# Pairing heads across the two halves of TensorE's rows, and a copy moved from ScalarE to VectorE, in four attentions of one kernel

### What does this kernel compute?

```python
# block 0 (block 1: the same with a causal mask, no bo)
q = hidden_states @ Wq
k, v = jnp.split(hidden_states @ Wkv, 2, axis=-1)
scores = jnp.einsum('bid,bjd->bij', q, k) * scale      # per head, 64 wide
probs = jax.nn.softmax(scores, axis=2)
out = _batch_to_heads(jnp.einsum('bij,bjd->bid', probs, v), HEADS) @ Wo + bo
# block 3
Q, K, V = (proj(Wq, bq), proj(Wk, bk), proj(Wv, bv))   # 16 heads, 8 wide
attn = jax.nn.softmax(jnp.einsum('bhqd,bhkd->bhqk', Q, K) * scale, axis=-1)
out = jnp.einsum('bhqk,bhkd->bhqd', attn, V).transpose(0, 2, 1, 3).reshape(B, S, D)
return out @ Wo + bo
```

### What does the change do?

`head_at(j)` gives which head the j-th place of an item's order takes: with four heads of 32 rows (`shared` is 2) it is 0, 2, 1, 3, so that a pass holds heads 0 and 2, then 1 and 3; with two heads it is 0, 1 as before. `scores` takes rows and queries by it, `weigh` the columns of the values and the rows of the output. The rest of the work of a place goes by j. With two heads, no bias and no rotary (a0, a1) the copy of the heads from PSUM goes to DVE, behind the maxima and ahead of the normalisations; in the others it stays on ACT.

```diff
@@ -375,6 +375,12 @@
 
             return (p * heads + j) % 2
 
+        def head_at(j):
+
+            return j % 2 * shared + j // 2 if shared > 1 else j
+
+        heads_on_dve = heads == 2 and not biased and not rotary
+
         with nc.Block() as block:
             @block.sync
             def _(sp):
@@ -479,10 +485,11 @@
                     if not first and heads > 1:
                         pe.wait_ge(max_ready if masked else exp_done, item_b * heads + j - 1)
                     bank = scores_p[buffer(p, j)]
-                    rows_of_head = slice(product_rows * (j // shared), product_rows * (j // shared + 1))
+                    head = head_at(j)
+                    rows_of_head = slice(product_rows * (head // shared), product_rows * (head // shared + 1))
                     for t in range(2):
                         k0, k1 = keys[t]
-                        queries = qk[p % 2][rows_of_head, tile_of(2 * (j % shared) + t)]
+                        queries = qk[p % 2][rows_of_head, tile_of(2 * (head % shared) + t)]
                         last = nc.tensor.matmul(bank[:, t * SEQ + k0:t * SEQ + k1], queries,
                                                 qk[p % 2][rows_of_head, keys_at + k0:keys_at + k1], start=True,
                                                 stop=True)
@@ -500,7 +507,7 @@
                         pe.wait_ge(v_ready, item_c + 1)
                         pe.wait_ge(added, item_c + 1)
                     pe.wait_ge(probs_t_ready, item_c * heads + j + 1)
-                    of_head = slice(hs * j, hs * (j + 1))
+                    of_head = slice(hs * head_at(j), hs * (head_at(j) + 1))
                     pt = probs_t[buffer(p, j)]
                     nc.tensor.matmul(out_p[of_head, 0:SEQ], v[p % 2][:, 0, of_head], pt[:, 0:SEQ], start=True, stop=False)
                     last = nc.tensor.matmul(out_p[of_head, late:SEQ], v[p % 2][:, 1, of_head], pt[:, SEQ:], start=False,
@@ -636,7 +643,7 @@
                             for j in pass_heads:
                                 copy_probs(k, p, j)
                         for j in pass_heads:
-                            if heads > 1 and j == heads - 1:
+                            if heads > 1 and j == heads - 1 and not heads_on_dve:
                                 copy_heads(k)
                             exps(k + 1, p + 1, j)
                     if heads == 1:
@@ -722,6 +729,10 @@
                         last = nc.vector.tensor_scalar(probs[p % 2][j][:, t, k0:k1], probs[p % 2][j][:, t, k0:k1],
                                                        inverse[:, j, t:t + 1], None, ALU.mult)
                     last.then_inc(probs_ready, 1)
+
+                def copy_heads(item_c):
+                    dve.wait_ge(heads_done, item_c + 1)
+                    nc.vector.tensor_copy(heads_t[:], out_p[:, 0:SEQ]).then_inc(heads_ready, 1)
 
                 def add_output(item_c, b):
                     dve.wait_ge(out_ready, item_c + 1)
@@ -759,6 +770,8 @@
                         pass_heads = range(pass_, min(pass_ + 2, heads))
                         for j in pass_heads:
                             maxima(k + 1, p + 1, j)
+                        if heads_on_dve:
+                            copy_heads(k)
                         for j in pass_heads:
                             if biased and heads > 1 and j == heads - 1:
                                 biased_qk(k + 2, p, buffers[2])
```

### What does the profiler show before the change?

How to read it: one execution, slowest core, us unless ns; L and a number is a source line. 1 busy time by engine, 2 the same in 40 slices (tenths; PEclk the granted TensorE clock), 3 DMA queues, 4 the chain that set the end, 5 groups by cost and what they waited for, 6 DMA issues and landing times. The chain is left out here.

```text
span 6939.8 us, 217494 instructions
## 1 busy us (share of the span) xinstructions
PE 6046.0 (87%) x78558; PEld 4283.0 (62%) x78558; DVE 5071.6 (73%) x14186; ACT 3941.9 (57%) x9650; POOL 2843.7 (41%) x2719
## 2 busy tenths in 40 slices
PE   6999878888988888888888888888888888789998
PEld 4666656666655666566566666665665665567675
DVE  4555435555657888888888888888888888578287
ACT  4777637776224555555556556555555555446365
POOL 0000010000003767667676666666676676330120
PEclk9999979999999999999999999999999999789999
DMA  1000000000002333333333334333333333110210
GB/s 35 26 26 26 28 22 31 29 29 23 10 10 85 105 84 86 90 96 87 84 102 90 81 81 109 80 83 90 96 87 84 99 87 84 40 41 16 88 35 24
DMA packets 297444, 435.36 MB, mean 63 GB/s; under 512 B 56750, under 2 KB 139966, under 8 KB 296318
## 3 DMA queue, kind: packets, MB, share of 16 engines
q1 hardware_dynamic: 280958, 405.64, 22.2%
q0 software_dynamic: 7936, 24.28, 1.2%
q10 hardware_dynamic: 8448, 4.20, 0.2%
HBM read 256.81 MB, written 111.28 MB: 53 GB/s over the span
## 5 line engine op out<-in xcount | busy, mean ns | idle before, releaser
L1068 PE MATMUL bank<-w_w,l_x 128*128 (+1 forms) x1536 | 866.7, 676 | 335.6 <-DVE l_by_sin L1385 275.2
L1000 POOL TENSOR_TENSOR l_rot<-l_rot,l_by_sin 128x512 f32<-128x512 f32 x768 | 962.1, 1275 | 283.9 <-DVE l_by_sin L1385 283.9
L1007 POOL TENSOR_TENSOR l_rot<-l_rot,l_norms 128x512 f32<-128x512 f32 x768 | 791.8, 1063 | 454.6 <-DVE l_norms L1406 454.6
L1381 DVE TENSOR_TENSOR l_rot<-bank,l_cos 128x512 f32<-128x512 f32 x768 | 517.4, 674 | 244.1 <-ACT l_squares L1263 243.8
L1068 PEld LDWEIGHTS bank<-w_w,l_x 128*128 128x128 f32 x1536 | 260.0, 198 | 630.5 <-issue 625.3
L1281 ACT ACTIVATE l_probs<-l_probs 128x512 f32<-128x512 f32 x384 | 241.2, 628 | 717.5 <-POOL l_probs L1014 717.5
L402 POOL DMA_DIRECT2D a_w<-in_a x23 | 13.0, 567 | 1478.7 <-PE bank L514 1355.5
L1020 POOL TENSOR_TENSOR l_probs<-l_probs,l_inverse 128x512 f32<-128x512 f32 x384 | 410.0, 1089 | 383.5 <-DVE l_inverse L1425 383.5
L1263 ACT ACTIVATE l_squares<-bank 128x512 f32<-128x512 f32 x768 | 459.5, 598 | 110.3 <-PE bank L1068 100.0
L1385 DVE TENSOR_TENSOR l_by_sin<-bank,l_sin 128x512 f32<-128x512 f32 x768 | 520.8, 678 | 0.9 <-POOL l_rot L1000 0.9
L601 ACT ACTIVATE a_probs<-bank,a_neg_max 128x256 f32<-128x256 f32 x780 | 363.2, 476 | 270.6 <-DVE a_neg_max L712 270.6
(11 more groups left out here) (264 smaller groups left out, 14128.3 us busy)
## 6 DMA issues: line engine op xcount, KB each, us to landing
l_v<-l_values SPq DMA_DIRECT2D x768, 256.0 KB, 4.8
l_values<-l_v_rows SPq DMA_DIRECT2D x192, 512.0 KB, 2.8
a_x<-normed_t SPq DMA_DIRECT2D x320, 128.0 KB, 2.0
l_stage_rows<-inner SPq DMA_DIRECT2D x98, 128.0 KB, 4.5
w_w<-in_w SPq DMA_DIRECT2D x6, 2048.0 KB, 10.2
l_shifted_half<-inner SPq DMA_DIRECT2D x98, 63.5 KB
f_w<-in_f SPq DMA_DIRECT2D x9, 514.5 KB, 3.2
a_w<-in_a POOLq DMA_DIRECT2D x18, 256.0 KB, 2.9
```

Of the source, the lines that this page charges most:

```text
L1000: nc.gpsimd.tensor_tensor(rot[s][n][:], rot[s][n][:], by_sin[n % 2][:], ALU.add).then_inc(summed, 1)
L1007: nc.gpsimd.tensor_tensor(mine, mine, along(norms[s][:, 8 * n:8 * n + 8], HD), ALU.mult)\
L1068: nc.tensor.matmul(rows_p[i][:], x[:, tile_of(i)], layer_w(layer, quad * QUAD, QUAD), start=True, stop=True).then_inc(rows_filled, 1)
L1381: nc.vector.tensor_tensor(rot[s][2 * a + i][:], rows_p[i][:], cos[:, i, :], ALU.mult)
```

### What were the times without the change?

| | before |
|---|---|
| device time, median of 3 | 6932.34 us |
| profiled execution: time, span | 6941.52 us, 6939.8 us |
| mean granted TensorE clock | 0.956 |
| busy over the span: PE, DVE, ACT, POOL | 87%, 73%, 57%, 41% |
| a0, 1200 to 1300 us: PE, DVE, ACT busy | 88.3, 58.4, 75.6 us |
| c3, 6700 to 6800 us: PE, DVE, ACT busy | 100.0, 83.5, 65.6 us |
| an item in a0, a1, c3 (from the timeline) | 5.65, 5.10, 9.67 us |
| copy of the heads on ACT, L607, in a: 304 times | mean 372 ns |
| in a1: start of that copy to start of the next exp | 1602.31 to 1602.58 us |
| DVE add of 128x256 from PSUM, L729 in a: 336 times | mean 412 ns |

### What was expected?

The first two attentions were bound by a loop from scores through exps and copy to transposes, the last two by TensorE, then VectorE. 6932 - 68 - 40 = 6824, taken as 6827 us for loop edges; range 6805 to 6862.

### What happened to the run time?

The kernel now needs 1.2% less time.

| | before | after |
|---|---|---|
| device time, median (all runs) | 6932.34 us (6929.46, 6932.34, 6941.69) | 6862.45 us (6817.04, 6862.45, 6870.83) |
| ratio, 95% interval | | 0.9877, 0.9832 to 0.9921 |
| profiled execution: time, span | 6941.52, 6939.8 us | 6862.45, 6860.8 us |
| mean granted TensorE clock | 0.956 | 0.945 |

The changed kernel is 70 us faster in the medians, and its three runs lie 54 us apart, those of before 12. The two profiled executions are 79.0 us apart in their spans. Cut where the stages begin (first instructions on tiles of each stage), they show that the net gain is a sum of two signs. The local layers are six layers of block 2 between a2 and a3, each of 16 iterations, 96 in all; the change doesn't touch their code.

The account below looks back on a forecast made before the run.

Parts of the forecast that it names:

- The copy of the heads, 68 us: First two attentions: ScalarE's copy leaves the loop for VectorE's idle gap; 256 items x 0.265 us = 68 us.
- The feared other outcome: First two attentions: VectorE's copy delays both normalisations, second head's scores pair with nothing; 37 us more, 6969 us; slower 0.03.
- The order of the heads, 40 us: Last two attentions: score passes pair on TensorE, an item falls 0.62 us from 9.67; 64 items, 40 us.
- DVE's floor of 9.05 us an item: Last two attentions: VectorE limits next; without its 0.37 and 0.27 us waits for TensorE, an item takes about 9.05 us.
- The waits for exp: Last two attentions: VectorE's waits for exp within its 9.67 us item, which the change was said to leave.
- PE's own saving: Last two attentions: two passes of paired scores save TensorE 1.7 us an item, half of it becoming idle time.

### Why was the prediction right, and in part wrong?

The time forecast was 6827 us, 105 less than before, with a range of 6805 to 6862; the measured median is 6862.45, at the range's upper end. It was faster, as forecast, but by a sum in which one term was right, one too small and one missing. The two errors have opposite signs: 15 us of gain too few, and 41 us of loss left out. They cancel in part, and that is luck: with the second alone the time would have been over the range.

- **The copy of the heads, 68 us.** The forecast was that ACT's copy holds the second exp back by 0.265 us in each of 256 items, and that DVE has an idle stretch of 0.42 us for it. That was right: an item fell from 5.65 to 5.38 us in a0 and from 5.08 to 4.82 in a1, DVE's copy took 0.42 us against 0.41 forecast, and all that lies before the local layers took 65.9 us less; with this part alone, 67.6. The feared other outcome, DVE's copy delaying the normalisations, didn't come: DVE had done the copy 0.09 us before the reciprocal that follows it, and that waited for the sums of the exp.
- **The order of the heads, 40 us.** The mechanism was right: PE was the limit, pairing lifts it (eight score instructions 1.99 to 1.14 us), and then DVE no longer waits for PE. The Trainium skill (TensorEngine Tiling (Array Packing), Key Properties) says that different tiles can execute weight loads and matmuls in parallel; the 1.99 and 1.14 us agree. The size was too small: 54.8 us measured (26.8 and 28.0). The term that failed is DVE's floor of 9.05 us an item, measured 8.82. It was taken as the item less DVE's two printed idle times, 0.37 and 0.27 us. But where DVE waits for nothing its next instruction starts 0.08 to 0.09 us before the last one's end is shown; a wait costs that overlap too: 0.64 + 0.17 = 0.81, measured 0.85. Two more steps failed and cancel. The waits for exp, which the forecast held fixed, grew from 0.22 and 0.23 to 0.42 us each, 0.40 more in an item, while two pauses between the maxima of the two heads went, 0.19 us each, which the timeline hides in a merged row (four maxima 1.62 us before, 1.42 after). And PE's own saving wasn't 1.7 us an item, half of it idle, but 1.06, since only one of two groups of scores pairs fully (1.14 and 1.78 us); 0.85 of it was used.
- **The missing term: the clock in the stage between.** This is the main cause that the gain is 70 us and not some 120. The forecast took the local layers, the stage of 3.8 ms between a2 and a3 whose code is untouched, as fixed. They took 41.3 us longer in the profiled run, with 136.5 us more at TensorE's 1.2 GHz: each of their 96 iterations has a PE gap of 2.7 us (a wait for DVE), and in it or just behind it the clock falls in some iterations and not in others, 276.5 us in all before, 413.0 after. Filling that gap with sixteen transposes that nothing reads brought this to 17 and 21 us in the two kernels; the local layers then took 3695.4 and 3695.8 us, and the kernels 6842.48 and 6716.63: 125.9 us apart (116.2 in the two profiled executions, 121 by the stages of the kernels without the filling). So the change is worth about 120 us, and in the mean of 14 and 9 runs, 88.7 us apart, some 30 to 37 of them go back to the clock.
- **What a us at 1.2 GHz costs.** From the traces with 413.0 and 20.5 us of it, (3835.0 - 3695.8) / (413.0 - 20.5) = 0.355 us. The other six traces lie within 9 us of that line. The Trainium skill (TensorE: Matmul & The Clock Gate, Terms) puts the penalty at the throttled time times one minus the clock share, half of it here. The runs show less, 0.355; that other engines bound part of the iteration would explain it, and wasn't tested.
- **Which part does it.** With the order of heads alone the mean was 66.5 us under before's, no less than its two attentions give. With the copy alone it was 32.8 us under (12 and 23 runs), where that part gives 67.6 ahead of the local layers. So the loss belongs to the copy's part, and it isn't that the stage starts some 60 us earlier: with 62 us of work that nothing reads ahead of it in the changed kernel, 56 of them were lost and hardly anything came back. The traces have one lasting difference: undisturbed iterations take 38.51 us in the median in the four traces of programs with the copy on DVE and 38.53 and 38.54 in the two without (with the gap filled, 38.52 against 38.54). Of 94 iterations, 66 to 72 take over 39 us with the copy on DVE, 56 and 61 without; those of 41.0 us are 25 to 38 and 10 and 16. That so small a difference shifts which iterations the clock falls in would explain it, but no run tested that. Why the clock costs more with the copy on DVE stays open, and so does what makes the 0.02 us in unchanged code.

### What carries over to other kernels?

Take the engine that will limit next, and count for each of its waits both the printed idle time and the overlap that a wait breaks; look into merged rows for pauses that are not printed, and ask which waits will grow once others are gone. A small gain in one stage can be eaten by the clock in another whose code is untouched, so compare traces stage by stage, with the granted clock beside each, before a difference is put down to the change. Where a loop has one PE gap of some us in each round and the granted clock falls there, filling it with work that nobody reads is worth a run: here it gave 102 and 136 us.

### What did the runs show of the hardware?

- In a loop with one PE gap of 2.7 us in each iteration of 38.5 us, the clock fell to 1.2 GHz in that gap or just behind it, and 56 to 72 of 94 iterations took over 39 us. Sixteen transposes put into the gap, which left 0.82 us of it, all but ended that: 9 of 94 in both kernels. That gave 102 us in the kernel before (6944.80 to 6842.48) and 136 in the changed one (6852.11 to 6716.63).
- What it costs differs between executions of one program: the changed kernel lay between 6817.04 and 6878.69 us in 9 runs, the filled ones within 7 and 9 us in 4 runs each. The Trainium skill (TensorE: Matmul & The Clock Gate, What's actually happening) calls the clock's window free-running, so that the same kernel meets it differently from run to run. The spreads agree, and they shrink where the gap is filled.
- It also differs in the mean between programs whose affected stage is the same code: by 35 us in 12 and 23 runs. Three runs of before within 12 us of each other had looked like a firm base; 34 more reached from 6922.91 to 6979.97 us.
